# Last spiking round: masks and counts in one run, and the first slot's input multiplied ahead of batch 6's logits

## The diff under test

The last round's job list becomes diagonals, masks, counts. Its transposes of batch 6 join the late ones behind the list, and TensorE does them and batch 6's logits after `begin()` (first slot's transpose and `up`, second slot's transpose). The running sums of batch 5 move behind the counts on TensorE. On VectorE the slot table goes behind batch 5's logit maximum and behind the diagonals, `positions(5)` and `normal2(6)` go between the two counts, and batch 6's maximum goes behind the copies of the first two slots' inputs. GpSimd takes batch 6's inverse root behind four scatters of batch 4, where it stood behind two.

```diff
--- before.py
+++ after.py
@@ -855,6 +855,9 @@
     if r + 1 < B:
         spikes = [("spike", r + 1, (s, half)) for s in range(2) for half in range(2)]
         spikes += [("spike_v", r + 1, j) for j in range(2)]
+    if r == B - 1:
+        jobs = [("diag", r, j) for j in range(2)] + [(kind, r, n) for kind, n in SCORES if kind == "mask"]
+        return jobs + [("count", r, j) for j in range(2)]
     if 0 <= r < B:
         for i, (kind, n) in enumerate(SCORES):
             jobs.append((kind, r, n))
@@ -877,7 +880,7 @@
 
 STAGE = [("turn", 0, j) for j in range(2)]
 STAGE += [job for r in range(-1, B) for job in round_jobs(r)]
-LATE = [("turn2", B - 1, j) for j in range(2)]
+LATE = [("turn2", b, j) for b in (B - 2, B - 1) for j in range(2)]
 IN_RING = [job for job in STAGE if job[0] not in ("logit", "sum")] + LATE
 PLACE = {job: n for n, job in enumerate(IN_RING)}
 LATE_BANK = PLACE[LATE[0]] % RING
@@ -1087,7 +1090,7 @@
 
         for r in range(1, B):
             for k, job in enumerate(paces(r)):
-                if k == 2:
+                if k == (4 if r == B - 1 else 2):
                     inverse_root(r - 1)
                 if k < 4 and r >= 3:
                     wait_filled(pool, job)
@@ -1117,8 +1120,8 @@
 
         def free_bank(job):
             n = PLACE[job]
-            if job == LATE[1]:
-                wait_taken(pe, LATE[0])
+            if job in LATE[1:]:
+                wait_taken(pe, LATE[LATE.index(job) - 1])
             elif n >= RING:
                 wait_taken(pe, IN_RING[n - RING])
             return bank_of(job)
@@ -1240,14 +1243,18 @@
                 do[kind](job)
                 if job == ("turn", 0, 1):
                     weights()
+        sums(B - 3)
         for job in IN_RING[PLACE[LATE[0]] - RING + 1:PLACE[LATE[0]]]:
             wait_taken(pe, job)
         begin()
+        for job in LATE[:2]:
+            turn2(job)
+        logits(B - 2)
         for m in range(SLOTS):
             if m == SUM_AT:
                 sums(B - 2)
             if m == TURN2_AT:
-                for job in LATE:
+                for job in LATE[2:]:
                     turn2(job)
             if m == LOGIT_AT:
                 logits(B - 1)
@@ -1317,6 +1324,9 @@
                 turned(job, zt2, lambda back: act.wait_ge(s_logit, back + 1))
             elif kind == "logit":
                 exp(b)
+        for job in LATE[:2]:
+            turned(job, zt2, lambda back: act.wait_ge(s_logit, back + 1))
+        exp(B - 2)
         for j in range(2):
             wait_filled(act, ("count", B - 2, j))
         gelu(0)
@@ -1531,6 +1541,12 @@
                 spiked(job)
             elif kind == "spike_v":
                 spiked_v(job)
+            elif b == B - 1 and kind in ("mask", "diag"):
+                if kind == "diag":
+                    on_diagonal(job)
+                elif args == 0:
+                    table(0)
+                    choose_and_spread(b)
             elif kind == "mask" and args == 0 and b:
                 if b == 2:
                     dve.wait_ge(s_c, N_CONST)
@@ -1540,14 +1556,12 @@
                 if args == 0 and b:
                     normal2(b - 1)
                 on_diagonal(job)
-            elif kind == "turn2" and b == PREFIX[0] and args == 0:
-                table(0)
             elif kind == "logit":
-                if b == B - 2:
-                    weights_of(0)
-                    weights_of(1)
                 less_max(b)
             elif kind == "count":
+                if job == ("count", B - 1, 1):
+                    positions(B - 3)
+                    normal2(B - 2)
                 counted(job)
                 if args == 1:
                     for k in range(KT // 2):
@@ -1563,10 +1577,13 @@
             if k == KT - 1:
                 slot(1)
 
+        weights_of(0)
+        weights_of(1)
         for j in range(2):
             wait_filled(dve, ("count", B - 2, j))
         copy_xt(0)
         copy_xt(1)
+        less_max(B - 2)
         choose(B - 2, beside_choice)
         variances(B - 1)
         slot(SUM_AT - 1)
```

## What the kernel has to compute

```python
x = conv_attention(x)                       # 8 images, 128 channels, 1024 tokens each; 8 heads
t = to_tokens(x)                            # 8 batches of 1024 tokens, 128 wide
# spiking attention, per batch
z = layernorm(t)
s_q, s_k, s_v = (z @ Wq.T >= .25), (z @ Wk.T >= .25), (z @ Wv.T >= .3)
mask = causal & (s_q @ s_k.T > .1)
t = t + mask @ s_v                          # "count"
# mixture of 8 experts, one expert for each token
z = layernorm(t)
prob = softmax(z @ Wr + br)                 # "logit"
routes, p_max = argmax(prob), max(prob)
for e in range(8):
    y = gelu(z @ W1[e] + b1[e]) @ W2[e] + b2[e]      # 128 -> 512 -> 128
    out += y * (routes == e)
t = t + out * (p_max / p_max)
```

## Baseline

| | |
|---|---|
| median of three runs | 1109.99 us |
| profiled execution's own time | 1111.88 us |
| its span | 1110.1 us |
| PE (TensorE) busy | 1058.3 us, 95% |
| DVE (VectorE) busy | 874.6 us, 79% |
| ACT (ScalarE) busy | 780.2 us, 70% |
| POOL (GpSimd) busy | 328.3 us, 30% |
| PE busy, 900 to 920 us | 19.93 of 20 us, granted clock 0.91 |
| PE busy, 920 to 940 us | 12.34 of 20 us, granted clock 0.70 |
| PE busy, 940 to 960 us | 18.29 of 20 us, granted clock 0.79 |

### One profiled run, no edit

How to read it: one execution, slowest core, us unless ns; L and a number is a source line. 1 busy time by engine, 2 the same in 40 slices (tenths; PEclk the granted TensorE clock), 3 DMA queues, 4 the chain that set the end, 5 groups by cost and what they waited for, 6 DMA issues and landing times. The chain is left out here.

```text
span 1110.1 us, 23588 instructions
## 1 busy us (share of the span) xinstructions
PE 1058.3 (95%) x7976; PEld 492.5 (44%) x7984; DVE 874.6 (79%) x1961; ACT 780.2 (70%) x1677; POOL 328.3 (30%) x386
## 2 busy tenths in 40 slices
PE   5999999999999999999999999999988997989996
PEld 2122333333233333323333333332357665889995
DVE  4979978987987998898898789899357876564474
ACT  2168777887887887787787778888756744645664
POOL 4041032105104111310510321002632656575453
PEclk8589999999999999999999999999989997999998
DMA  4506104402700530360071043000070112233364
GB/s 108 110 1 178 33 2 113 99 8 58 153 2 1 143 68 1 83 129 2 14 171 27 1 116 77 2 2 21 1 190 10 35 35 70 59 86 86 96 206 143
DMA packets 58635, 76.09 MB, mean 69 GB/s; under 512 B 15464, under 2 KB 33896, under 8 KB 58520
## 3 DMA queue, kind: packets, MB, share of 16 engines
q1 hardware_dynamic: 53944, 65.50, 24.6%
q0 software_dynamic: 4320, 8.89, 2.4%
q10 hardware_dynamic: 256, 0.20, 0.1%
HBM read 47.64 MB, written 26.65 MB: 67 GB/s over the span
## 5 line engine op out<-in xcount | busy, mean ns | idle before, releaser
L744 DVE TENSOR_REDUCE neg_half<-slot 128x1 f32<-128x512 f32 x1024 | 636.9, 682 | 90.9 <-PE slot L526 87.3
L658 ACT ACTIVATE probs<-ring 128x512 f32<-128x512 f32 x1024 | 532.9, 602 | 98.0 <-PE ring L535 97.4
L535 PE MATMUL ring<-stack_q,stack_k 50*128 50x512 bf16 (+1 forms) x2048 | 412.8, 382 | 0.9 <-issue 0.9
L526 PE MATMUL slot<-stack_k,stack_q 48*128 48x512 bf16 x1024 | 366.8, 392 | 12.2 <-DMA stack_q<-parts_dram 9.6
L569 PE MATMUL acc<-probs,v_sb 128*32 128x512 f32 x2048 | 274.4, 608 | 0.0
L535 PEld LDWEIGHTS ring<-stack_q,stack_k 50*128 50x128 bf16 (+1 forms) x2048 | 131.0, 94 | 235.8 <-issue 172.6
L526 PEld LDWEIGHTS slot<-stack_k,stack_q 48*128 48x128 bf16 x1024 | 96.0, 94 | 158.8 <-DVE neg_half L744 106.4
L1706 ACT ACTIVATE mask<-bank,w_of 128x128 f32<-128x128 f32 x284 | 80.8, 368 | 52.4 <-PE bank L1672 52.0
L445 POOL CAST m_parts<-neg_max 128x16 bf16<-128x16 f32 x32 | 6.3, 196 | 345.9 <-DVE neg_max L750 345.9
L1645 POOL DMA_INDIRECT rows_tok<-mask,x_in x71 | 72.5, 1021 | 58.7 <-DVE mask L1740 52.7
L1672 PE MATMUL bank<-xt,w_of 128*128 128x128 f32 x568 | 78.8, 283 | 5.7 <-DVE w_of L1730 3.7
(11 more groups left out here) (178 smaller groups left out, 998.8 us busy)
## 6 DMA issues: line engine op xcount, KB each, us to landing
parts_dram<-parts SPq DMA_DIRECT2D x30, 384.0 KB, 5.0
stack_k<-parts_dram SPq DMA_DIRECT2D x32, 192.0 KB, 3.9
stack_q<-parts_dram SPq DMA_DIRECT2D x64, 96.0 KB, 3.8
x_in<-rows_in SPq DMA_DIRECT2D x71, 64.5 KB, 2.3
xp<-in_x SPq DMA_DIRECT2D x8, 512.0 KB, 5.0
stack_k<-parts_dram SPq DMA_DIRECT2D x32, 128.0 KB, 3.5
xr<-in_x SPq DMA_DIRECT2D x8, 512.0 KB, 3.7
out<-zt SPq DMA_DIRECT2D x16, 256.0 KB, 3.4
```

What stands on the lines that cost most here:

```text
L526: return pe.matmul(out[:, :], queries(u, BB, q % 2, ht)[rows, qt * P:(qt + 1) * P], stack_k[u % STACK_BUFS][rows, BB, ht, half * HALF:(hal ...
L535: return pe.matmul(out[:, :], stack_k[s % STACK_BUFS][rows, run, ht, kt * P:(kt + 1) * P], queries(s, run, half, ht)[rows, :], start=run = ...
L658: act.activation(probs[:, j % PROBS, h, :], ring[n % S_BANKS][:, :], ACT.Exp).then_inc(s_empty[n % S_BANKS], 1)
L744: dve.tensor_reduce(neg_half[q % 2][:, half, k:k + 1], slot[n % M_BANKS][:, :], AX.X, ALU.max, negate=True).then_inc(m_empty[n % M_BANKS], 1)
```

## Timing with the edit

New time over old: 1.0038, so close to no change.

The changed kernel takes 1115.05 us (median of 12 runs, 1112.15 to 1117.76) against 1112.67 us for the kernel before in 12 runs beside it. The ratio is 1.0038, 95% interval 1.0023 to 1.0052, which would be about 4 us; the two medians themselves lie 2.4 us apart. The changed kernel is slower, by somewhere between 2.4 and 4 us. The profiled execution took 1116.85 us, with a span of 1115.1 us; its PE busy time is 1059.5 us against 1058.3 us.

The account below looks back on a forecast made before the run. From about 1000 us on TensorE's own pace bounds the slots, so their start counts: first `down` 2.5 to 4.5 us later, less 1 to 2 us from a higher clock, summed to +2.5 us, 1112.5 us, range 1108 to 1117.

Parts of the forecast that it names:

- within 0.5%: Whole kernel: the time stays within 0.5% of the kernel before, chance 0.78; slower by more 0.16, faster by more 0.06.
- main path: Last round into first slots: first `up` about 2.5 us earlier, then transposes, logits, exponential and gelu delay the first `down`.
- the clock: TensorE around the first slots: work closer together raises the clock and gives 1 to 2 us back.
- TensorE's wait of 5.13 us goes: Wait for batch 5's choice disappears, so batch 7's masks and counts are through near 929 us, some 7 us earlier.
- the ring: Free for the slots only once VectorE has taken the second count, forecast at 935 us.
- the row: VectorE does slot table (4.4 us), choice (2.9 us), then counts, positions and z2 (some 4 us) in sequence, until 935 us.
- Transposes and logits end at 943.5 to 945.5: Batch 6's work behind the first `up`; first gelu then ends at 947 to 949, first `down` 2.5 to 4.5 us later.
- A higher clock, with the work closer together: First slots: 1 to 2 us back, as a `down` takes 2.01 us at half clock and 1.06 at full.
- The way to the other side: Earlier counts and loads give first slots full clock, four multiplications save 4 us: 1107.5 us; faster by over 0.5% 0.06.
- the wrong mark: Start of the first `down`, 944.59 us before, taken as when the slots get going; forecast 2.5 to 4.5 us later.

Follow-up runs that it names:

- the other two kernels: The kernel before, and the changed kernel with batch 6's transposes and logits again ahead of the first slot; with useless multiplications in their waits 1109.85 and 1110.38 us.

## Review

### Why the prediction was right, and which term was off

The prediction was 1112.5 us, 2.5 us above before, in a range of 1108 to 1117, with "within 0.5%" as the likeliest case. Measured: 1115.05 us against 1112.67 for the kernel before, a ratio of 1.0038 (1.0023 to 1.0052). The kernel before had itself taken 1109.99 us in the three runs that the prediction started from. So the medians differ by 2.4 us, as forecast, while the ratio says about 4 and the two traces 5.0. Direction and main path held: the first multiplication comes earlier, and the logits, the exponential and the first gelu later. One term, the clock, had the wrong sign, and how near the forecast came owes something to luck.

**The main cause.** Batch 6's transposes and logits, moved behind the first slot's `up`, end later, and ScalarE's exponential and, behind it, the first gelu hang on them: TensorE waits 1.28 us for that gelu ahead of the first `down`. (With the moved work put behind the first `down`, it was VectorE's choice for batch 6, inside which the third slot's weights are copied, that held TensorE up.) From the start of batch 5's logits to the end of batch 6's took 18.8 us before and 26.2 us after. With that order undone and the new round kept, the kernel took 1111.29 us, ratio to before 1.0005 (0.9988 to 1.0022): the loss is gone within the interval. With the order alone on the old round it took 1118.27 us, ratio 1.0062 (1.0042 to 1.0082). Much of what the order costs it costs through the clock: in the changed kernel the granted clock fell in TensorE's wait of 2.68 us, at about 929 us, and with waits of 3.23 and 1.81 us to follow it is 0.50 (1.2 GHz) from 930 to 952 us; with useless multiplications in these waits it is 1.00 from 934 to 942 us, and the time falls to 1111.62 us, ratio 1.0003 (0.9986 to 1.0019). In the traces the order costs 3.6 us on the new round, of which 1.7 are gone when the waits are filled. The rest of what filling wins, 2.2 of 3.9 us, the other two kernels won from it too.

**"TensorE's wait of 5.13 us goes, masks and counts are through near 929 us."** They were through at 927.0 us instead of 936.1, 2 us earlier than forecast. But the wait had only shrunk and moved behind them, as the next point shows.

**"VectorE has it all in one row, so the ring comes free near 935 us, the first `up` starts near 937."** VectorE took the second count by 933.08 us, and the first `up` started at 935.69: the row was right, each end 1.3 to 2 us early. That `up` came 4.1 us earlier than before, not 2.5. Ahead of it, from batch 5's logits on, TensorE's waits of over 0.3 us came to 9.4 us (the three largest 2.68 for the choice, 3.23 for the second count and 1.81 for the input copy), where they had been 7.6 (5.13, 1.19 and 1.27). By itself the new round costs 1.3 us in the trace, and the measured time can't tell it from nothing.

**"Transposes and logits end at 943.5 to 945.5, the first gelu at 947 to 949, and the first `down` is 2.5 to 4.5 us later."** The logits ended at 945.0 and the first `down` started at 948.40 instead of 944.59, 3.8 us later. The end of the logits is in part luck: the first `up` started 1.3 us earlier than forecast, and the logits, entered at their length at full clock of 1.95 us, took 1.6 us longer. ScalarE went exponential, table load (1.28 us), gelu, one right behind the other. The Trainium skill, "ScalarE: Activation LUTs", section "What ACT_TABLE_LOAD costs", gives about 1283 ns for the load, and the trace agrees; it also adds a drain of about 1380 ns to every switch, and here the gelu started 1.31 us after the exponential's end, so no such drain was paid on top.

**"A higher clock, with the work closer together, gives 1 to 2 us back."** This step failed, and its sign was wrong. Only the masks and counts ran closer together and at full clock. Then the clock stayed at half over the first `up`, the transposes, the logits, the second `up` and the first `down`, and to about 952 us. In the kernel before, the two `up` and the first `down` had run at half clock too (2.04, 2.04 and 2.01 us), but the logits hadn't: they took 3.56 us where they had taken 1.95, and TensorE's busy time over the same work rose by 1.4 us instead of falling. The forecast's own sum is also loose: 2.5 to 4.5 us less 1 to 2 us has its middle at 2.0, not 2.5. The Trainium skill, "TensorE: Matmul & The Clock Gate", Part 1, says that only two levels of the clock exist, half and full. The trace agrees: the windows here read 0.50 or 1.00 where they hold no change of level.

**The way to the other side, full clock from the first slot and 1107.5 us,** didn't occur, for the same reason. With the waits filled the first two `up` ran at full clock (1.13 and 1.14 us) and the first `down` and the third `up` still at half (2.07 and 1.92 us), and the time only came back to that of before.

**The first `down` was the wrong mark.** The prediction measured the loss by its start. Moving the transposes and logits behind it let it start 8 us earlier in the stretch, and the kernel still took 1116.85 us, ratio 1.0051 (1.0032 to 1.0071), no faster than the changed one: the third slot's `up` then waited 2.94 us for VectorE. The mark to follow was the end of batch 6's logits, and what waits for them on ScalarE and on VectorE.

**What stays open.** The split between order and clock comes from one traced execution of each kernel, and executions of one kernel scatter by some 5 us. With the waits filled, new and old order took 1111.62 and 1110.38 us, which the intervals don't tell apart; by the times alone, all of the order's cost could be clock. Why ratio and medians differ in the size of the loss, 4 against 2.4 us, is open too. No run took the slot table alone out of VectorE's new row, or GpSimd's moved inverse root alone back.

### What to carry to other kernels

When independent work is pulled ahead of a result that two other engines wait for in program order, follow that result and not the first visible product of the work moved: here, counted from the start of batch 5's logits, a first multiplication 3.4 us earlier was paid for with logits that ended 7.4 us later. List TensorE's waits after a reordering by place, and ask which work runs at which clock behind them: here the logits, which had run at full clock, moved to where it was at half, and took 3.56 instead of 1.95 us. Filling such waits with useless multiplications is a cheap way to measure the clock's share, as it leaves every dependence in place.

### What the runs showed of the hardware

The 16 multiplications of the logits have only 8 columns each, and still took 1.8 times as long at half the clock: 1.95 us at 1.00, 3.56 us at 0.50. They load 16 fp32 weight tiles of 128x128, and those loads took 1.86 us at full clock and 3.49 at half, so the loads fill nearly all of the time, which suggests that they set the pace, and they slow down with the clock.

In the kernel before, 20 useless multiplications in its wait of 5.1 us and 6 behind the first slot's transpose brought the yardstick down by 2.2 us and the time by 0.05% (-0.21 to +0.12%): a gain in one stretch of the trace of one execution isn't yet a gain in the median.
